# A GAT and graph layer in a loop over 16 batches: the leaky slope in ACT's bias pass, and the batch loop written out

## What was changed

ACT's pass over each score tile calls a parametric ReLU with alpha 0.01 in place of the identity, with the same input and bias. DVE's pass that scaled and took the larger is gone, with its semaphore, and the mask pass waits for ACT directly. The loop is gone: all steps are written out on every engine, and every wait is on a constant. `wait_apart` becomes a plain wait.

```diff
     def steps(eng, step, drain=None):
-        for t in range(FIRST_STEP, LOOP_FROM):
-            step(t)
-        with eng.Fori(LOOP_FROM, B - 2) as t:
-            step(t)
-        for t in range(B - 2, B):
+        for t in range(FIRST_STEP, B):
             step(t)
         for t in range(B, B + 2):
             (drain or step)(t)
...
-    def wait_apart(eng, sem, value, reached):
-        if not isinstance(value, int):
-            eng.compute_val(value)
-        eng.wait_ge(reached, 1)
-        wait(eng, sem, value)
...
                 for i in tiles:
                     bias = f_out[:, 0, i:i + 1] if head is None else f1[:, i, head:head + 1]
-                    nc.scalar.activation(score[SCORE_BUFFER[s]][:, i, :], bcast, ACT.Identity, bias=bias)\
+                    nc.scalar.activation(score[SCORE_BUFFER[s]][:, i, :], bcast, ACT.Prelu, bias=bias, alpha=SLOPE)\
                         .then_inc(logits_ready, 1)
...
                 for i in tiles:
                     dve.wait_ge(logits_ready, 4 * (n - 1) + i + 1)
-                    stt(out=tile[:, i, :], in0=tile[:, i, :], scalar=SLOPE, in1=tile[:, i, :], op0=ALU.mult,
-                        op1=ALU.max).then_inc(leaky_ready, 1)
-                for i in tiles:
-                    wait_apart(dve, leaky_ready, 4 * (n - 1) + i + 1, ident_ready)
                     ttr(out=tile[:, i, :], in0=tile[:, i, :], in1=mask[:, i, :], scale=1.0, scalar=LOWEST,
                         op0=ALU.add, op1=ALU.max, accum_out=rowmax[:, s, i:i + 1]).then_inc(masked_ready, 1)
...
-                wait_apart(pool, rinv_ready, n, ident_ready)
+                pool.wait_ge(rinv_ready, n)
```

More of the change, by code:

```diff
@@ L57 @@
 OUT_SLOT = 2
-FIRST_STEP, LOOP_FROM = -1, 2
+FIRST_STEP = -1
 class Tally:
@@ L73, in after @@
         at = names.index(name) + 1
[L74 to L78, removed]
+        before = sum(self._has(s, n) for s in range(FIRST_STEP, t) for n in names)
+        return before + sum(self._has(t, n) for n in names[:at])
 def build(nc, x, adj, W_heads, a_heads, W_out, a_out, w1, b1, w2, b2, gamma, beta, L1_W, L1_b, out):
@@ L99, in exists @@
     def exists(t, offset):
-        return not isinstance(t, int) or 0 <= t + offset < B
+        return 0 <= t + offset < B
     def does_h0(t, ahead):
-        return ahead == (isinstance(t, int) and t == FIRST_STEP) and exists(t, 1)
+        return ahead == (t == FIRST_STEP) and exists(t, 1)
     def has_unit(t, slot):
@@ L113, in wait @@
     def wait(eng, sem, value):
-        if not isinstance(value, int) or value > 0:
+        if value > 0:
             eng.wait_ge(sem, value)
-    def wait_apart(eng, sem, value, reached):
-        if not isinstance(value, int):
-            eng.compute_val(value)
-        eng.wait_ge(reached, 1)
-        wait(eng, sem, value)
-    def steps(eng, step, drain=None):
-        for t in range(FIRST_STEP, LOOP_FROM):
-            step(t)
-        with eng.Fori(LOOP_FROM, B - 2) as t:
-            step(t)
-        for t in range(B - 2, B):
+    def steps(eng, step, drain=None):
+        for t in range(FIRST_STEP, B):
             step(t)
@@ L154, in no_heads @@
         def no_heads(t):
-            return isinstance(t, int) and t >= B
+            return t >= B
         def dh_bank(t):
@@ L238, in build @@
         bcast_ready = sem("bcast_ready")
-        logits_ready, leaky_ready, masked_ready = sem("logits_ready"), sem("leaky_ready"), sem("masked_ready")
+        logits_ready, masked_ready = sem("logits_ready"), sem("masked_ready")
         negmax_ready, exp_done, rinv_ready, probs_ready = (
@@ L335, in halves, with gen_claim @@
                 return ap_of(0), ap_of(1)
-            def gen_claim(t, use, apart=False):
+            def gen_claim(t, use):
                 names = list(GEN_USES)
@@ L344, in gen_claim @@
                         s, at = s - 1, len(names) - 1
-                    if isinstance(s, int) and s < FIRST_STEP:
+                    if s < FIRST_STEP:
                         return
@@ L351, in gen_claim @@
                     pe.wait_ge(out_ready, s - 1)
-                elif apart:
-                    wait_apart(pe, gen_evacuated, GEN_EVAC.after(s, before), ident_ready)
                 else:
@@ L447, in f1_columns @@
                     return
-                gen_claim(t, "f1", apart=True)
+                gen_claim(t, "f1")
                 for i in range(NT):
@@ L566, in step @@
             def step(t):
-                if isinstance(t, int) and t == FIRST_STEP + 1:
+                if t == FIRST_STEP + 1:
                     pe.wait_ge(halves_lo, HALVES)
@@ L683, in logits @@
                     act.wait_ge(bcast_ready, n)
-                    if isinstance(t, int) and t == FIRST_STEP and slot == 6:
+                    if t == FIRST_STEP and slot == 6:
                         act.wait_ge(halves_lo, 3)
@@ L831, in later_weights @@
             def later_weights(t):
-                if isinstance(t, int) and t == FIRST_STEP:
+                if t == FIRST_STEP:
                     split_hi(3, HALVES)
@@ L942, in layer_norm @@
                     nc.vector.bn_stats(bn[:, k, i, :], src_tiles[:, i, :]).then_inc(stats[k], 1)
-                wait_apart(dve, stats[k], 8 * (m - 1) + 4, ident_ready)
+                dve.wait_ge(stats[k], 8 * (m - 1) + 4)
                 for i in range(NT):
@@ L1306, in out_diagonal @@
                     pool.wait_ge(bcast_ready, unit_no(t, OUT_SLOT))
-                wait_apart(pool, fout_ready, 8 * t + 4, ident_ready)
+                pool.wait_ge(fout_ready, 8 * t + 4)
                 for j in range(NT):
```

## The program it belongs to

```python
def _gat_heads(x, adj, W, a):
    Wh = jnp.einsum('bnf,hfo->bhno', x, W)
    f1 = jnp.einsum('bhno,ho->bhn', Wh, a[:, :O])
    f2 = jnp.einsum('bhno,ho->bhn', Wh, a[:, O:])
    e = f1[:, :, :, None] + f2[:, :, None, :]
    e = jnp.where(e > 0, e, LEAKY_ALPHA * e)        # LEAKY_ALPHA = 0.01
    e = jnp.where(adj[None, None] > 0, e, NEG_INF)
    attn = jax.nn.softmax(e, axis=-1)
    return jnp.einsum('bhnm,bhmo->bhno', attn, Wh)
...
h = relu(layernorm(x))                              # shortened
h = elu(_gat_heads(h, adj, W_heads, a_heads))       # 4 heads, joined
o = elu(_gat_heads(h, adj, W_out, a_out))           # 1 head
x = x + layernorm(relu(o @ w1 + b1) @ w2 + b2 + o) * gamma + beta
h = relu(layernorm(x))
x = x + deg * (h @ Wi + b) + adj @ (h @ Wj)
```

## The kernel as it stood

| | before |
|---|---|
| time, median of 3 runs (lowest to highest) | 1639.67 us (1634.96 to 1640.42) |
| span of the profiled execution | 1638.4 us |
| PE busy | 1424.5 us, 87% |
| PE weight load busy | 1222.5 us, 75% |
| DVE busy | 1342.7 us, 82% |
| ACT busy | 1099.5 us, 67% |
| POOL busy | 673.4 us, 41% |
| mean granted TensorE clock | 0.963 |
| chain that ended last | PE 33%, DVE 30%, issue 21%, POOL 6%, ACT 4% |

### Its profile

One profiled execution on the slowest core, in us unless ns is written; L12 is line 12 of the kernel. 1 busy time (PEld: TensorE's weight loads), 2 busy tenths in 40 slices (PEclk: granted clock), 3 DMA queues, 4 the chain that ended last, 5 costly groups with the idle time before them and its releaser, 6 DMA issues.

```text
span 1638.4 us, 26697 instructions
## 1 busy us (share of the span) xinstructions
PE 1424.5 (87%) x8888; PEld 1222.5 (75%) x8888; DVE 1342.7 (82%) x2670; ACT 1099.5 (67%) x1902; POOL 673.4 (41%) x556
## 2 busy tenths in 40 slices
PE   3788989989898998989899898989989898998674
PEld 2677777878787787877778787777878787787564
DVE  7677898897979889797988979888897988888533
ACT  5667767676676767667677766767776676776331
POOL 1334454443434444343544434354443435444311
PEclk9889999999999999999999999999999999999877
DMA  5000000000000000000000000000000000000000
GB/s 173 1 14 2 13 14 14 26 13 26 13 13 13 13 26 13 23 15 13 13 13 26 13 17 22 13 13 13 26 13 16 23 13 13 1 27 1 26 22 17
DMA packets 30104, 31.70 MB, mean 19 GB/s; under 512 B 1265, under 2 KB 28913, under 8 KB 30065
## 3 DMA queue, kind: packets, MB, share of 16 engines
q1 hardware_dynamic: 30064, 31.20, 5.9%
HBM read 22.81 MB, written 8.39 MB: 19 GB/s over the span
## 4 chain that ended last, share of the span: by engine, by line
PE 33%; DVE 30%; issue 21%; POOL 6%; ACT 4%; DVEq 1%; POOLq 0%; ACTq 0%
DVE score L988 6%; DVE score L992 5%; POOL score L1273 5%; PE ps_gen L330 4%; PE ps_gen L332 4%; PE ps_gen L331 4%; PE ps_gen L512 4%; DVE probT L937 4%; PE ps_z L330 3%; PE ps_turn L369 3%; PE ps_z L332 3%; PE ps_z L331 3%; DVE value L937 2%; DVE y L1084 2%; DVE bn L942 2%
## 5 line engine op out<-in xcount | busy, mean ns | idle before, releaser
L1273 POOL TENSOR_SCALAR score<-score,rinv 128x512 f32<-128x512 f32 x320 | 318.4, 1012 | 282.1 <-DVE rinv L1003 282.1
L988 DVE SCALAR_TENSOR_TENSOR score<-score 128x512 f32<-128x512 f32 x320 | 309.4, 1006 | 4.5 <-ACT score L693 3.7
L659 ACT ACTIVATE probT<-ps_turn 128x512 fp32r<-128x512 f32 x320 | 188.1, 593 | 173.1 <-PE ps_turn L369 122.5
L369 PE MATMUL ps_turn<-ident,score 128*128 128x128 f32 x1280 | 192.7, 286 | 105.7 <-POOL score L1273 88.5
L369 PEld LDWEIGHTS ps_turn<-ident,score 128*128 128x128 f32 x1280 | 157.4, 147 | 143.2 <-POOL score L1273 49.7
L992 DVE CUSTOM_DVE_ANT_0 score<-score,mask 128x512 f32<-128x512 f32 x320 | 260.4, 848 | 0.0
L1286 POOL TENSOR_TENSOR zT<-elu,zT 128x1024 fp32r<-128x1024 f32 x64 | 159.7, 2495 | 234.8 <-ACT zT L659 234.8
L937 DVE TENSOR_TENSOR probT<-ps_turn,probT 128x512 fp32r<-128x512 f32 x320 | 217.7, 684 | 43.7 <-ACT probT L659 40.4
L712 ACT ACTIVATE score<-score,negmax 128x512 f32<-128x512 f32 x320 | 227.2, 715 | 20.9 <-DVE negmax L996 20.9
L330 PE MATMUL ps_z<-probT,value 128*128 128x512 f32 x512 | 216.8, 423 | 12.3 <-DVE elu L1018 9.7
L332 PE MATMUL ps_z<-probT,value 128*128 128x512 f32 x512 | 203.2, 397 | 0.0
(11 more groups left out here) (144 smaller groups left out, 3497.2 us busy)
## 6 DMA issues: line engine op xcount, KB each, us to landing
xin<-in_x SPq DMA_DIRECT2D x16, 512.0 KB, 3.5
xres<-in_x SPq DMA_DIRECT2D x16, 512.0 KB, 3.5
out<-h1f SPq DMA_DIRECT2D x16, 512.0 KB, 2.9
score<-in_L_gnn_W_heads SPq DMA_DIRECT2D x2, 512.0 KB, 5.7
score<-in_adj SPq DMA_DIRECT2D x1, 1024.0 KB, 10.9
score<-in_L_gnn_W_out SPq DMA_DIRECT2D x1, 1024.0 KB, 13.4
elu<-in_L_gnn_a_heads SPq DMA_DIRECT2D x1, 512.0 KB, 7.6
h1f<-in_L_gnn_a_heads SPq DMA_DIRECT2D x1, 512.0 KB, 8.7
```

Source lines behind the costliest of these rows:

```text
L369: last = nc.tensor.transpose(ps_turn[:, c % 2, i * P:(i + 1) * P], p[:, i, c * P:(c + 1) * P], ident[:, :])
L659: return nc.scalar.activation(dst, src, ACT.Copy)
L988: stt(out=tile[:, i, :], in0=tile[:, i, :], scalar=SLOPE, in1=tile[:, i, :], op0=ALU.mult, op1=ALU.max).then_inc(leaky_ready, 1)
L1273: nc.gpsimd.tensor_scalar(p, p, rinv[:, s, i:i + 1], 1.0, ALU.mult, ALU.mult).then_inc(probs_ready, 1)
```

## A guess before measuring

PE was taken to bound the kernel, DVE close behind. PE's idle 8.1 us a step over 15 steps capped the gain at about 120 us; three quarters, 90 us, gave 1550 us, between 1505 and 1610 us.

## On the chip

Change in run time: -8.5%.

The changed kernel takes 1498.61 us (median of 4 runs, 1498.08 to 1499.36) where the kernel before takes 1639.63 us (4 runs, 1634.96 to 1640.42). The ratio is 0.9146, with a 95% interval of 0.9133 to 0.9159: 141 us less.

A forecast was written before the change was run, and what follows sets the result against it.

The forecast's parts named there:

- PE bounds the kernel, DVE close behind: Whole step of 96 us: PE is busy for 87.9 us and sets the limit, DVE follows with 83.4 us.
- The gain is capped by PE's idle time: Over 15 full steps: the gain can't exceed PE's idle 8.1 us a step, about 120 us; matmuls stay as they are.
- three quarters of it, 90 us, come: Share of the 120 us expected as gain, 90 us; ACT's and POOL's fixed orders keep the rest.
- DVE falls to about 64 us a step: DVE's busy time: removing 320 leaky passes, 19.3 us a step, takes it from 83.4 to about 64 us.
- At the start of a step the row inverse comes earlier: Start of a step: without two leaky passes of 3.48 us the inverse comes earlier, shortening PE's stand of 3.58 us.
- ACT's pass keeps its 693 ns: ACT's pass over a score tile keeps its shape and should still take 693 ns with the parametric ReLU.
- the 1755 us of the rival: ACT table loads between parametric ReLU and exponential add 205 us to 1550; all slower ways together: one chance in ten.
- The loop's register arithmetic counts for nothing: Loop control on the engines: its register arithmetic goes too, not priced apart by any row and counted as nothing.

## Review

### Why the prediction was right about the side and too small in size

The main cause of the measured gain of 141 us: 320 passes of DVE are gone from a list that it works off in fixed order, and PE no longer waits for what stands behind them. With these passes taken out, the loop kept and the identity left on ACT (the slope is then left out), the ratio to the kernel before was 0.915, that of the whole change; with as many passes on an unread tile put into the changed kernel it took 1637.95 us, and the gain was gone. Of the 6.3 us of PE's idle time that went in a step, 3.2 us were waits for DVE's own results, 0.6 us a wait for an addition of POOL, and 2.4 us the stand behind POOL's scaling of the rows. In that stand the scaling starts about 1.4 us earlier against PE's work, and it takes 3.65 us in place of 4.52, since fewer DVE passes run beside it. How much of the whole gain comes in this second way, through POOL, was not tested apart.

- **PE bounds the kernel, DVE close behind.** Half right. PE was the busiest engine with 87.9 us of a step of 95.9, but DVE's list set the pace: in the written-out kernel with all leaky passes the chain was 49% DVE and 33% PE. After the change PE is busy for 84.7 of 86.4 us, 98%, and does set it.
- **The gain is capped by PE's idle time, 8.1 us a step or 120 us, and three quarters of it, 90 us, come.** This step failed. The share was right: idle time fell from 8.0 to 1.7 us, 6.3 us or 78% of the 8.1, which makes 95 us in 15 steps. The cap was not. PE's busy time isn't fixed work: for the same 556 matmuls it fell from 87.86 to 84.74 us, 3.1 us a step or 47 us, and that is nearly all of the error of 51 us. Half of it is the clock: before, each step of the loop had 3.4 us at half the clock behind the stand of 3.6 us, and the matmuls in that stretch took 1.56 us longer than the same ones after, 23 us over 15 steps. With one pair of passes put back, neighbouring steps with and without such a drop differ by 1.52 us of busy time, the same. The other half, 1.55 us a step, lies at the waits: a matmul that is recorded as overlapping its neighbour by a few tenths of a microsecond counts in full when PE then has to wait. The ends of matmuls are modelled, so it is open how much of this PE really worked; but the step got shorter by it. The granted clock of 0.98 stood in the very row that the sum was made from.
- **DVE falls to about 64 us a step.** It fell to 68.0. The leaky passes took up some waiting for POOL (1006 ns in the mean, about 0.6 us where nothing held them); that waiting passed to the mask pass, which went from 848 to 1023 ns. Over the whole run that cost little, since DVE then had slack: with four passes put back in front of its wait of 4 us the ratio to the kernel before was 0.914, against 0.915 without them. At the start of a step, where the mask pass is held in front of the row inverse, PE still stands for 1.15 us; no run shows what it would be without the hold.
- **At the start of a step the row inverse comes earlier, though a mask pass may be held by the same addition.** Right, with its reservation: a mask pass is held for 2.90 us, and PE's stand falls from 3.57 to 1.15 us. But this spot is not the whole mechanism. Its pair of passes put back alone cost 33 us of the 141; and spare passes behind this row inverse, which didn't delay it, made the same stand 1.4 us longer, since they slowed POOL's scaling.
- **ACT's pass keeps its 693 ns.** Right: 693 ns. One table load of 1.3 us stands in the whole trace after, as before, and none at the changes between parametric ReLU and exponential; ACT's busy time is 1091.5 us against 1099.5; the 1755 us of the rival didn't come.
- **The loop's register arithmetic counts for nothing.** Nearly: written out with all passes kept, the kernel was 0.6% faster. In the change this is not added to the rest, since PE sets the pace by then. The longer program cost nothing that could be seen.

### What to carry to other kernels

An engine that works in fixed order can be the limit at 87% busy: ask what its list delays, and whether a wait behind the removed work would take it up. Two passes of twenty were worth 33 us in one place, and four were worth nothing in front of a wait of 4 us.

A cap from TensorE's idle time can be too low where the granted clock of the stretch is under 1.00: a stand that is removed also gives back the slow matmuls behind it. Look at the clock of the few microseconds behind each stand before capping a gain. Short waits hide some more: here about 1.5 us a step of recorded busy time went with them.

A pass that is taken off DVE can also make POOL faster. Where the two run side by side, compare POOL's times as well.

### What was not expected of the hardware

- Behind a stand of PE of 3.57 us the granted clock was 0.50 for 3.4 us in the kernel before; behind one of 1.15 us it stayed at 1.00. With a stand of 2.37 us in the run with one pair put back it fell in ten of 13 steps and stayed up in three, at a cost of 1.5 us where it fell.
- The share of "issue" in the chain of the looped kernel, 21%, says nothing of the loop's cost: written out it was 2%, with 0.6% less time. The chain before shows how it comes about: of the pair of leaky passes that took 3.48 us on the timeline, since POOL held the second, 0.74 us were put down to DVE and 2.66 us to "issue":

```profile
705.65 0.74 DVE score L988 x2
706.39 2.66 issue
709.05 0.14 DVE score L992
```

- A DVE pass with two SBUF inputs that meets POOL's addition of 2.4 us takes 2.9 us in place of 0.68, be it the leaky pass (before) or the mask pass (after). It goes the other way too: POOL's scaling pass takes 0.69 us where no such DVE pass runs beside it and 1.1 to 1.65 us where one does.
